# Expert stage with the down projection three units behind and the transpose two units ahead

## The edit

TensorE's order in unit n becomes gate/up of n, transpose of x for n+2, down of n-3, hid_t of n-1. ScalarE's becomes silu of n, high part of n+2, y of n-3, hidT of n-1; VectorE does the product of n first and then the low part of n+2. hidT gets four places in SBUF in place of two, and y is written to the two projection banks, unused in this stage, and no longer beside hidT's source. The packed expert numbers of a group no longer hold those of the two units before it; a second register holds the previous group's, so that there are two register loads per group, and they stand after hid_t. Work per unit is the same.

```diff
@@ buffers
-        hidT = sb("hidT", [P, 2, INTER])
+        hidT = sb("hidT", [P, 4, INTER])
@@ TensorE
-                    last = mm(bank_h[i][:, INTER:INTER + E], hidT[:, i, c * P:(c + 1) * P], wdn[:, ds(e, 1), c * E:(c + 1) * E].rearrange("p e n -> p (e n)"),
+                    last = mm(bank_p[i % 2][:, 0:E], hidT[:, i % 4, c * P:(c + 1) * P], wdn[:, ds(e, 1), c * E:(c + 1) * E].rearrange("p e n -> p (e n)"),
                               start=c == 0, stop=c == IC - 1)
...
                 for i in range(QU):
                     n_ = j * QU + i
-                    if not (final and i == QU - 1):
-                        transpose_x(j, i + 1)
 
                     pe.wait_ge(xbT_lo, n_ + 1)
 
                     for a, b_ in ((1, 0), (0, 0), (0, 1)):
                         last = mm(bank_g[i % 2][:, :], xbT[a][:, i % 2, :], wgu[b_][:, ds(e[i], 1), :].rearrange("p e n -> p (e n)"), start=a == 1, stop=b_ == 1)
                     last.then_inc(gu_ps, 1)
-                    if i == PACK_AT and not final:
-                        load_pack(j + 1)
-                    if not first or i >= 2:
-                        down(n_ - 2, i % 2, e[i - 2])
+                    if not (final and i >= QU - 2):
+                        transpose_x(j, i + 2)
+                    if not first or i >= LAG:
+                        down(n_ - LAG, (i - LAG) % QU, e[i - LAG])
                     if not first or i >= 1:
                         hid_t(n_ - 1, (i + 1) % 2)
+                    if i == PACK_AT and not final:
+                        load_pack(last_reg, j)
+                        load_pack(pack_reg, j + 1)
                 return e
@@ ScalarE
-                    act.wait_ge(y_out[i // HALF], (j - (1 if i >= QU - 2 else 0)) * 16 * HALF)
-
-                A(yb[:, i, :], bank_h[i % 2][:, INTER:INTER + E], ACT.Copy, scale=yw[:, i:i + 1]).then_inc(y_sb, 1)
+                    act.wait_ge(y_out[i // HALF], (j - (1 if i >= QU - LAG else 0)) * 16 * HALF)
+
+                A(yb[:, i, :], bank_p[i % 2][:, 0:E], ACT.Copy, scale=yw[:, i:i + 1]).then_inc(y_sb, 1)
...
-                x_hi(n_ + 1, (i + 1) % 2)
                 silu_of(n_, i % 2)
-                if not first or i >= 2:
-                    y_of(n_ - 2, (i - 2) % QU, j, y_first)
+                if not (final and i >= QU - 2):
+                    x_hi(n_ + 2, i % 2)
+                if not first or i >= LAG:
+                    y_of(n_ - LAG, (i - LAG) % QU, j, y_first)
                 if not first or i >= 1:
-                    ht_of(n_ - 1, (i - 1) % 2)
+                    ht_of(n_ - 1, (i - 1) % QU)
@@ VectorE
                     next(t, None)
-                    if not (final and i == QU - 1):
-                        x_lo(n_ + 1, (i + 1) % 2)
+                    hidden(n_, i % 2)
                     next(t, None)
-                    hidden(n_, i % 2)
+                    if not (final and i >= QU - 2):
+                        x_lo(n_ + 2, i % 2)
```

More of the change, by code:

```diff
@@ L34 @@
 PAIRS_FIRST = 4
+LAG = 3
 C_ADD_AT = (11, 12)
@@ L200, in program @@
         unit_row = sb("unit_row", [P, UNITS], i32)
-        unit_e = sb("unit_e", [P, 2 + UNITS])
+        unit_e = sb("unit_e", [P, UNITS])
         own_terms = sb("own_terms", [P, GROUPS, QU])
         own_f = sb("own_f", [P, GROUPS])
-        own_i = sb("own_i", [P, GROUPS], i32)
-        before_i = sb("before_i", [P, GROUPS], i32)
         unit_pack = sb("unit_pack", [P, GROUPS], i32)
@@ L425, in _ @@
                 link(g.memset(powers[:, i:i + 1], float(NE ** i)))
-            link(g.memset(unit_e[:, 0:2], 0.0))
             link(g.iota(tok2[:, :].rearrange("p (b t) -> p b t", b=B), [[2 * S, B], [2, NT]], base=0, channel_multiplier=2 * NT, allow_small_or_imprecise_dtypes=True))
@@ L667, in _, with load_pack, group_experts @@
             pe.wait_ge(table_ready, 1)
[L669 to L678, removed]
+            pack_reg, last_reg = pe.alloc_register("pack"), pe.alloc_register("last")
+            def load_pack(reg, j):
+                pe.reg_load(reg, unit_pack[0:1, ds(j, 1)])
+            def group_experts(first):
+                most = (1 << 3 * QU) - 1
+                own = pe.snap(pack_reg, min_val=0, max_val=most)
+                at = {i: (own, 3 * i) for i in range(QU)}
+                if not first:
+                    past_ = pe.snap(last_reg, min_val=0, max_val=most)
+                    at.update({i: (past_, 3 * (QU + i)) for i in range(-LAG, 0)})
+                return {i: ((number >> k) & (NE - 1)).with_bounds(min_val=0, max_val=NE - 1) for i, (number, k) in at.items()}
             def transpose_x(j, i):
@@ L702, in group @@
             def group(j, first, final):
-                e = group_experts()
+                e = group_experts(first)
                 for i in range(QU):
                     n_ = j * QU + i
-                    if not (final and i == QU - 1):
-                        transpose_x(j, i + 1)
                     pe.wait_ge(xbT_lo, n_ + 1)
@@ L714, in group @@
                     last.then_inc(gu_ps, 1)
-                    if i == PACK_AT and not final:
-                        load_pack(j + 1)
-                    if not first or i >= 2:
-                        down(n_ - 2, i % 2, e[i - 2])
+                    if not (final and i >= QU - 2):
+                        transpose_x(j, i + 2)
+                    if not first or i >= LAG:
+                        down(n_ - LAG, (i - LAG) % QU, e[i - LAG])
                     if not first or i >= 1:
                         hid_t(n_ - 1, (i + 1) % 2)
+                    if i == PACK_AT and not final:
+                        load_pack(last_reg, j)
+                        load_pack(pack_reg, j + 1)
                 return e
-            load_pack(0)
+            load_pack(pack_reg, 0)
             transpose_x(0, 0)
+            transpose_x(0, 1)
             NJ = GROUPS
@@ L729, in _ @@
             e = group(NJ - 1, False, True)
-            down(UNITS - 2, UNITS % 2, e[QU - 2])
+            down(UNITS - 3, QU - 3, e[QU - 3])
             hid_t(UNITS - 1, (UNITS - 1) % 2)
-            down(UNITS - 1, (UNITS - 1) % 2, e[QU - 1])
+            down(UNITS - 2, QU - 2, e[QU - 2])
+            down(UNITS - 1, QU - 1, e[QU - 1])
         @block.scalar
@@ L759, in ht_of @@
                 act.wait_ge(ht_ps, n_ + 1)
-                A(hidT[:, i, :], bank_h[i][:, 0:INTER], ACT.Copy).then_inc(ht_sb, 1)
+                A(hidT[:, i % 4, :], bank_h[i % 2][:, 0:INTER], ACT.Copy).then_inc(ht_sb, 1)
             def u_of(k, par):
@@ L844, in y_of, with unit @@
                 if not first:
-                    act.wait_ge(y_out[i // HALF], (j - (1 if i >= QU - 2 else 0)) * 16 * HALF)
-                A(yb[:, i, :], bank_h[i % 2][:, INTER:INTER + E], ACT.Copy, scale=yw[:, i:i + 1]).then_inc(y_sb, 1)
-            def unit(j, i, first, y_first):
+                    act.wait_ge(y_out[i // HALF], (j - (1 if i >= QU - LAG else 0)) * 16 * HALF)
+                A(yb[:, i, :], bank_p[i % 2][:, 0:E], ACT.Copy, scale=yw[:, i:i + 1]).then_inc(y_sb, 1)
+            def unit(j, i, first, y_first, final):
                 n_ = j * QU + i
-                x_hi(n_ + 1, (i + 1) % 2)
                 silu_of(n_, i % 2)
-                if not first or i >= 2:
-                    y_of(n_ - 2, (i - 2) % QU, j, y_first)
+                if not (final and i >= QU - 2):
+                    x_hi(n_ + 2, i % 2)
+                if not first or i >= LAG:
+                    y_of(n_ - LAG, (i - LAG) % QU, j, y_first)
                 if not first or i >= 1:
-                    ht_of(n_ - 1, (i - 1) % 2)
+                    ht_of(n_ - 1, (i - 1) % QU)
             x_hi(0, 0)
+            x_hi(1, 1)
             for i in range(QU):
-                unit(0, i, True, True)
+                unit(0, i, True, True, False)
             for i in range(QU):
-                unit(1, i, False, i < 2)
+                unit(1, i, False, i < LAG, False)
             with act.Fori(2, GROUPS - 1) as j:
                 for i in range(QU):
-                    unit(j, i, False, False)
+                    unit(j, i, False, False, False)
             J = GROUPS - 1
[L869 to L876, removed]
+            for i in range(QU):
+                unit(J, i, False, False, True)
+            y_of(UNITS - 3, QU - 3, J + 1, False)
+            ht_of(UNITS - 1, QU - 1)
+            y_of(UNITS - 2, QU - 2, J + 1, False)
+            y_of(UNITS - 1, QU - 1, J + 1, False)
             for g, (first, batches, act_tiles) in enumerate(C_GROUPS):
@@ L1281, in table @@
                 inc(v.tensor_copy(unit_ef[:, :], unit_w[:, :]))
-                c = inc(v.tensor_scalar(unit_e[:, 2:2 + UNITS], unit_w[:, :], float(NE - 1), None, ALU.min))
+                c = inc(v.tensor_scalar(unit_e[:, :], unit_w[:, :], float(NE - 1), None, ALU.min))
                 yield
                 wait(c)
```

(8 more changed lines are left out.)

## The computation

```python
x = x + _layernorm(attn(_layernorm(x)))           # linear attention, elu + 1
xf = _layernorm(x).reshape(-1, 128)
xn = layernorm(xf) * ln_scale + ln_bias
probs = softmax(xn @ gate_w.T)
tk_probs, tk_idx = top_k(probs, 2)                # normalised to a sum of 1
out = swiglu(xf, sWg, sWu, sWd)                   # shared expert
for e in range(8):
    out += w[:, e:e + 1] * (silu(xf @ Wg[e]) * (xf @ Wu[e])) @ Wd[e]
x = x + _layernorm(out)
```

## The kernel as it stood

| what | value |
|---|---|
| time, median of 3 (lowest to highest) | 693.75 us (692.83 to 696.18) |
| profiled execution: time, span | 694.24 us, 692.5 us |
| busy, whole span: TensorE matmul, its weight loads | 459.5 us (66%), 338.6 us (49%) |
| busy, whole span: VectorE, ScalarE, GpSimd | 399.1, 325.7, 307.3 us |
| expert stage: first transpose, last gate/up pass | 370.29 us, 604.53 us after the start |
| granted TensorE clock from 400 to 550 us | 1.00 of full |
| TensorE busy from 400 to 550 us | 46.67, 46.03, 46.46 us of each 50 |

### One profiled run, no edit

One profiled execution on the slowest core, in us unless ns is written; L12 is line 12 of the kernel. 1 busy time (PEld: TensorE's weight loads), 2 busy tenths in 40 slices (PEclk: granted clock), 3 DMA queues, 4 the chain that ended last, 5 costly groups with the idle time before them and its releaser, 6 DMA issues.

```text
span 692.5 us, 11763 instructions
## 1 busy us (share of the span) xinstructions
PE 459.5 (66%) x2573; PEld 338.6 (49%) x2574; DVE 399.1 (58%) x1756; ACT 325.7 (47%) x882; POOL 307.3 (44%) x325
## 2 busy tenths in 40 slices
PE   0558898687868786516705899989999897950000
PEld 0346565555546564314404677767777676740000
DVE  5787888486858585925402444444444443426997
ACT  2234546354534544112203666766666665640462
POOL 3700033444444444444571555555555454547551
PEclk9888999799989999756956999999999999985555
DMA  8500000111001111111212222222222222227513
GB/s 268 196 31 0 1 22 32 35 34 35 31 31 35 35 36 34 36 34 38 65 55 60 81 81 76 85 76 80 81 77 80 73 80 68 68 76 324 182 61 121
DMA packets 39142, 50.47 MB, mean 73 GB/s; under 512 B 8515, under 2 KB 31686, under 8 KB 38086
## 3 DMA queue, kind: packets, MB, share of 16 engines
q1 hardware_dynamic: 30662, 31.74, 14.2%
q0 software_dynamic: 8448, 18.37, 7.4%
HBM read 26.36 MB, written 23.72 MB: 72 GB/s over the span
## 4 chain that ended last, share of the span: by engine, by line
PE 32%; DMA 21%; issue 14%; DVE 13%; POOL 12%; ACT 3%; SPq 3%; another core or an unknown queue 0%; POOLq 0%; ACTq 0%; DVEq 0%
DMA slots_dram<-u_row,slot_i 19%; PE bank_g L713 11%; PE bank_h L698 11%; POOL slots_dram L459 10%; PE bank_h L691 5%; PE bank_t L685 2%; DVE st_c L927 2%; DVE keep L1417 2%; POOL routed_dram L469 1%; ACT hidT L760 1%; PE bank_p L551 1%; SPq L336 1%; POOL wgu_hi L479 1%; DMA keep<-in_L_attn_x 1%; DVE r_c L910 1%
## 5 line engine op out<-in xcount | busy, mean ns | idle before, releaser
L459 POOL DMA_INDIRECT slots_dram<-u_row,slot_i x128 | 123.9, 968 | 207.1 <-DMA slots_dram<-u_row,slot_i 118.0
L469 POOL DMA_INDIRECT routed_dram<-att,yi x136 | 130.2, 958 | 125.1 <-issue 67.4
L698 PE MATMUL bank_h<-wdn,hidT 128*128 x544 | 93.1, 294 | 19.9 <-ACT hidT L760 15.2
L1364 DVE TENSOR_TENSOR xbT_lo<-bank_t,xbT_hi 128x128 fp32r<-128x128 f32 x136 | 39.7, 292 | 110.1 <-ACT xbT_hi L840 88.8
L698 PEld LDWEIGHTS bank_h<-wdn,hidT 128*128 128x128 f32 x544 | 71.6, 191 | 59.1 <-issue 58.7
L1015 DVE TENSOR_TENSOR hid<-act_g,bank_g 128x256 f32<-128x256 f32 x136 | 57.3, 421 | 39.1 <-ACT act_g L756 25.5
L848 ACT ACTIVATE att<-bank_h,yw 128x128 f32<-128x128 f32 x136 | 49.9, 367 | 39.9 <-PE bank_h L698 23.3
L756 ACT ACTIVATE act_g<-bank_g 128x256 f32<-128x256 f32 x136 | 52.4, 386 | 33.3 <-PE bank_g L713 24.3
L713 PE MATMUL bank_g<-wgu_hi,xbT_lo 128*128 x136 | 66.2, 487 | 1.5 <-DVE xbT_lo L1364 0.7
L685 PE MATMUL bank_t<-ident,u_row 128*128 128x128 f32 x136 | 37.7, 279 | 27.3 <-DMA u_row<-slots_dram 27.3
L760 ACT ACTIVATE hidT<-bank_h 128x256 f32<-128x256 f32 x136 | 51.3, 377 | 8.1 <-PE bank_h L691 6.5
(11 more groups left out here) (217 smaller groups left out, 987.1 us busy)
## 6 DMA issues: line engine op xcount, KB each, us to landing
u_row<-slots_dram SPq DMA_DIRECT2D x136, 72.0 KB
keep<-in_L_attn_x SPq DMA_DIRECT2D x8, 512.0 KB, 4.0
wgu_hi<-routed_dram SPq DMA_DIRECT2D x4, 1024.0 KB, 5.7
wgu_lo<-routed_dram SPq DMA_DIRECT2D x4, 1024.0 KB, 7.5
out_dram<-keep SPq DMA_DIRECT2D x8, 512.0 KB, 2.6
routed_dram<-att,yi POOLq DMA_INDIRECT x136
slots_dram<-u_row,slot_i POOLq DMA_INDIRECT x128
keep<-in_L_ffn_Wg SPq DMA_DIRECT2D x2, 512.0 KB, 6.1
```

Of the source, the lines that this page charges most:

```text
L459: g.indirect_dma_start(slots_dram, bass.IndirectOffsetOnAxis(ap=slot_i[par][:, c * NT + t:c * NT + t + 1], axis=0), u_row[par][:, t, :], N ...
L469: g.indirect_dma_start(routed_dram, bass.IndirectOffsetOnAxis(ap=yi[:, i:i + 1], axis=0), yb[:, i, :], None).then_inc(y_out[i // HALF], 16)
L698: last = mm(bank_h[i][:, INTER:INTER + E], hidT[:, i, c * P:(c + 1) * P], wdn[:, ds(e, 1), c * E:(c + 1) * E].rearrange("p e n -> p (e n)" ...
L1364: v.tensor_tensor(xbT[1][:, i, :], bank_t[i][:, 0:E], xbT[0][:, i, :].bitcast(f32), ALU.subtract).then_inc(xbT_lo, 1)
```

## On the chip

Change in run time: +1.7%.

The kernel after takes 707.03 us, the median of 10 runs (704.73 to 711.47); the kernel before took 695.61 us beside it. The ratio is 1.017 with a 95% interval of 1.0144 to 1.0196: slower, where 677 us had been forecast. The span of the profiled execution grew from 692.5 to 704.3 us. From the first gate/up pass of the expert stage to the last it was 239.8 us (371.7 to 611.5) and is 250.4 us (370.8 to 621.2), so nearly all of the difference lies there. (The table of the kernel before gives 604.53 us as its last gate/up pass; that is where the timeline behind the earlier trace rows ended. The last pass starts at 611.50 us, are of the group before the last, and over the whole stage a unit took 1.78 us.)

What follows compares the result with a forecast made beforehand. The prediction took TensorE to set the pace in the expert stage: 1.62 us per unit in place of 1.74, 0.12 us times 136 units, 16 us off, so about 677 us, with 8 chances in 10 for 666 to 691 us.

Steps and rivals of the forecast that it cites:

- TensorE loses about 0.2 us per unit in front of down: Expert stage, TensorE: 1.74 us per unit against 1.53 unstalled, about 0.21 us lost, most of it in front of down.
- a third unit of lag removes it: With down of n-3 a whole unit more lies between hid_t and down, so the wait on hidT's copy should go.
- 0.12 us per unit back: Expert stage: 1.62 us per unit expected in place of 1.74; 0.12 us times 136 units is 16 us off.
- The sum: Reckoning of the expert stage: 0.12 us saved on each of 136 units, 16 us off, so about 677 us.
- GpSimd at 1.48 us per scatter as a floor: GpSimd's scatters take 0.96 us plus 0.52 us of issue, claimed as a floor of 1.48 us per unit.
- The rival: Scatter lands a unit later, tails stall VectorE 0.8 us per half group, 27 us; near 704 us. Slower by over 0.5%: 0.09.
- the added register load costs little: TensorE, expert stage: nothing is added to its work but one register load per group.
- down's wait came from too short a distance to hidT's copy: Only a transpose and a gate/up between hid_t and down of n-2: too short for the copy whenever ScalarE is late.

## Afterwards

### Why the prediction was wrong

**That TensorE loses about 0.2 us per unit in front of down, and that a third unit of lag removes it: right.** Down's idle matmul time between 400 and 550 us fell from 10.7 to 0.2 us, and the unstalled step from one unit to the next from 1.53 to 1.47 us.

**That this gives 0.12 us per unit back, 1.62 us in place of 1.74: wrong, and the step that failed.** The kernel became 1.7% slower (707.03 against 695.61 us). The sum took the other engines' rates as fixed: GpSimd at 1.48 us per scatter as a floor, ScalarE late for reasons of its own, SyncE not in the sum at all. What the runs showed in its place: the time beyond the unstalled pace rose from 0.29 to 0.43 us per unit. The 0.20 us in front of down went, and 0.21 us in front of gate/up and 0.14 us in front of hid_t came. The 1.48 us were no floor, since GpSimd started scatters 1.26 us apart as soon as the y came that fast, and scatters so close hold SyncE and make ScalarE late.

**The main cause of the measured outcome** is the third unit of lag on down and y. With down put back at two units behind and all the rest of the change kept, the kernel took 703.07 us against 704.4 of the kernel before: no loss. On the same chip, the kernel with the lag of three and its register loads moved took 714.11 us. The way from the lag to the loss goes by bunched scatters. With the lag of three, TensorE no longer stops when ScalarE is late. ScalarE then catches up with two or three y within 2 us, and GpSimd scatters them 1.26 us apart (44 of 105 scatters start under 1.35 us after the one before, against 5 of 110 before the change). Such a pair is followed by holds of 0.7 us each on SyncE, instructions that take that long though they wait for nothing, and by y copies on ScalarE that start over 0.5 us late (20 of 106, against 4 of 111), which makes the next bunch. From 400 to 600 us SyncE is held for 40% of the time against 9%; its four loads of x take 7.1 and 6.2 us against 5.3 and 5.4. That the scatters come first was shown by a kernel with the lag of three and a small write ahead of every scatter: no scatter under 1.35 us, holds 2%, loads 5.2 us, no late y. That kernel was itself slower (730.26 us), since the write made GpSimd need 1.95 us per unit. So the lag is shown as the cause of the loss, and close scatters as the cause of the holds; that holds and late copies make up the lost time is read from the traces, for no run ended them and came out faster.

**A smaller part of the loss is TensorE's clock,** which the sum did not have. In the expert stage from 375 us on, where both kernels had come to full clock, the granted clock fell to half of full, 1.2 GHz, for 3.4 us once before the change and three times after it, each time behind stalls (TensorE was busy for 0.5 to 2.1 of the 3.4 us before). At half clock it did 13 to 16 matmuls in those 3.4 us, in the 3.4 us behind them 24. By these numbers a fall costs some 1.3 us, and the two more some 2.6 us of the 10.6 by which the stage grew (an estimate).

**The rival, that the scatter lands a unit later and stalls VectorE's tails, to end near 704 us: right in the time and in the wait, but not enough as the cause.** The tails' idle time between 400 and 550 us rose from 9.3 to 31.7 us, some 1.2 us more for each half group. But with places of their own for the tails' results, so that they waited 0.8 us in all, the kernel still took 715.08 us, against 711.12 us of the same kernel with the wait; it stood waiting for x instead (12.7 us). The kernel before with the same edit took 691.34 us, so without the tails' wait on either side the change still cost 3.4%. With the tails one unit later it took 721.18 us, and also waited for x (16.2 us). A wait that disappears without a gain was one face of the cause, not the cause. That the tails begin only when a scatter has landed is the trace's reading: they start 2.43 us or more behind the start of the scatter that they wait for, whose row shows 0.96 us. By the Trainium skill (Perfetto Trace Analysis, "DMA Instruction — SWDGE (GPSIMD)"), the end that the profile gives such an instruction is that of writing the descriptors, not of moving the data; the trace agrees, with those 2.43 us beside 0.96 us.

**That the added register load costs little: right as far as it was tested.** The two loads take 0.30 us each and stand in the open between hid_t and gate/up, but with them moved behind gate/up the kernel took 714.11 us (1.018 of before), no gain.

**That down's wait came from too short a distance to hidT's copy: right as to the distance, open as to why ScalarE was late.** With down back at two units and all the rest of the change kept, down's idle time was 9.8 us; at three it was 0.2 us. Close scatters were not what made ScalarE late there: in the kernel before all 18 waits for hidT between 400 and 550 us, 10.4 us in sum, come before 548 us, and up to then no two scatters start under 1.46 us apart. Its two bunches came after that, the second with a wait of 3.12 us behind it. Two runs lost the wait at the old distance. With the scatters of the kernel before moved to 1.95 us apart it fell to 0.1 us, but gate/up then stood 24.7 us, which gives hidT the time. With places of their own for the tails' results and GpSimd's loop written out it fell to 3.4 us, and the kernel before became 1.8% faster (691.34 against 704.57 us): most of the wait could go without a third unit of lag.

**What stays open:** how the 1.7% divides among late loads of x, late silu and y copies, the tails and the clock; whether scatters spaced by some 1.5 us would make the lag of three pay; by what mechanism a scatter holds another engine; and whether it does so when no profile is being recorded. None of these was tried.

### What to carry to other kernels

Taking a wait off the critical engine can also take away what kept the engines behind it in step: look at how the outputs will be spaced when the engine catches up, and not only at their mean rate. If a freed wait shows up again as another wait and no time comes back, look for an instruction that takes longer than its median although it waits for nothing. And measure a spacer before it is used: 0.17 us of work with a wait on it cost GpSimd some 0.7 us per unit.

### What the runs showed of the hardware

- Indirect scatters of 128 rows of 512 bytes that GpSimd started 1.26 us apart were followed, within 1.3 us of the second one's start, by 1.7 holds of SyncE on average (44 of them after the change; 2.0 for the five before it). A hold here is a gap of over 0.6 us between the starts of two SyncE instructions the second not a wait for the tails. At 1.35 to 1.5 us apart there were 0.04 before the change (25 scatters), but 1.27 in the kernel after (11 scatters), where these follow bunches. At 1.95 us apart SyncE was held in 1 to 3% of the time.
- After the change a hold was 0.63 to 0.74 us long (one of 112 was 1.39 us), came up to six times with less than 0.05 us between, and fell on register operations, assertions and DMA issues alike. TensorE went on through them: 5.27 matmul records per us during the holds, 5.27 in the whole window of the kernel after. During the 25 holds of the kernel before it was 3.86 against 5.57; eight of these lie in one bunch, where down waited 3.12 us.
- On GpSimd a scatter behind a 0.17 us write with a wait started 0.82 us after the write's end, where two scatters in a row stand 0.30 us apart.
